# The low part of h formed by VectorE behind its sixth low part of G, in place of by GpSimd

## The edit

GpSimd's `split_h` in the loop is removed (its call for group 0, ahead of the loop, stays). VectorE does the same two subtractions behind its `Glo` of chunk 5, the fifth that it forms in a step and the sixth of the step's eight, ahead of `mask_scores`.

```diff
@@ gpsimd, body
                 if prev is not None:
                     rstd(prev, mv2, mv2_done, ve2, rs2, rs2_steps)
-                if nxt is not None:
-                    split_h(nxt, 1 - p)
@@ vector
+            def split_h(n, p):
+
+                dve.wait_ge(u_ready, KH * (n - 1))
+                for k in range(KD):
+                    dve.wait_ge(h_act, 2 * (KD * n + k) + 2)
+                    nc.vector.tensor_tensor(Hlo[p][:, k, :], hT[:, k, :], Hhi[p][:, k, :].bitcast(F32),
+                                            ALU.subtract).then_inc(h_lo, 1)
@@ vector, body, c == 5
                             w1_lo(l + 1, 2, 5)
                         if first_of_layer(l, i):
                             w2_lo(l, 5, KH)
+                        if nxt is not None:
+                            split_h(nxt, 1 - p)
                         if last is not None:
                             mask_scores(last, group(l, i, 3), layer(l, i, 3))
```

## The program it belongs to

```python
h = jnp.maximum(_layernorm(x), 0.0)
x = x + gnn(h, adj)
# gnn, for each of 3 layers:
scores = leaky_relu(si[:, :, None] + sj[:, None, :] + attn_b[l])   # slope 0.2; masked by adj + I > 0
attn = softmax(scores)
h = layernorm(x + attn @ x, g1[l], beta1[l])
ff = gelu(h @ W1[l] + b1[l]) @ W2[l] + b2[l]                        # W1 256x1024, W2 1024x256
x = layernorm(h + ff, g2[l], beta2[l])
```

## Baseline

| | before |
|---|---|
| time, median of 3 (lowest to highest) | 1283.2 us (1283.05 to 1284.08) |
| the profiled execution: its time, and its span | 1283.45 us, 1281.6 us |
| TensorE matmuls busy | 1234.8 us, 96% |
| VectorE busy | 1150.7 us, 90% |
| ScalarE busy | 1063.8 us, 83% |
| GpSimd busy | 577.8 us, 45% |
| `Hlo` on GpSimd (L364), 96 operations | 139.4 us, 1472 ns mean |
| `Glo` on VectorE (L698), 288 operations | 199.8 us, 694 ns mean |

### Its profile

One profiled execution on the slowest core, in us unless ns is written; L12 is line 12 of the kernel. 1 busy time (PEld: TensorE's weight loads), 2 busy tenths in 40 slices (PEclk: granted clock), 3 DMA queues, 4 the chain that ended last, 5 costly groups with the idle time before them and its releaser, 6 DMA issues.

```text
span 1281.6 us, 26871 instructions
## 1 busy us (share of the span) xinstructions
PE 1234.8 (96%) x7936; PEld 1116.6 (87%) x7936; DVE 1150.7 (90%) x2976; ACT 1063.8 (83%) x1945; POOL 577.8 (45%) x538
## 2 busy tenths in 40 slices
PE   3699999999999999999999999999999999999997
PEld 3588998888889989999999999998999999999996
DVE  6889999999999899989998999899989998998755
ACT  3799989988988888888888888888888888888852
POOL 1444445444544444345344534444545555455543
PEclk9699999999999999999999999999999999999998
DMA  8211111111200004000000000000111121112112
GB/s 214 58 42 51 42 34 41 43 47 33 91 9 9 10 18 119 10 8 16 8 8 8 16 8 9 14 13 9 43 42 48 41 74 49 41 53 61 42 34 82
DMA packets 58475, 51.32 MB, mean 40 GB/s; under 512 B 13616, under 2 KB 51376, under 8 KB 58416
## 3 DMA queue, kind: packets, MB, share of 16 engines
q1 hardware_dynamic: 44880, 38.17, 10.1%
q10 hardware_dynamic: 13536, 12.42, 3.5%
HBM read 42.09 MB, written 8.48 MB: 39 GB/s over the span
## 4 chain that ended last, share of the span: by engine, by line
PE 72%; issue 10%; DVE 9%; POOL 4%; ACT 3%; DMA 1%; DVEq 1%; ACTq 0%; POOLq 0%; SPq 0%
PE F L997 32%; PE U L972 31%; PE T L947 5%; PE T L956 2%; DVE junk L585 1%; PE T L940 1%; DVE Glo L698 1%; DVE xs L745 1%; POOL Hlo L364 1%; DVE st L687 1%; DVE xs L737 1%; DVE r L680 1%; POOL rs L346 1%; DMA xs<-in_x_dram 1%; POOL Glo L369 1%
## 5 line engine op out<-in xcount | busy, mean ns | idle before, releaser
L997 PE MATMUL F<-W2hi,Ghi 128*128 128x256 f32 x1536 | 443.5, 289 | 6.7 <-DVE W2lo L758 6.0
L997 PE MATMUL F<-W2lo,Ghi 128*128 128x256 f32 x1536 | 429.2, 279 | 0.0
L997 PE MATMUL F<-W2hi,Glo 128*128 128x256 f32 x1536 | 428.8, 279 | 0.0
L494 ACT ACTIVATE G<-U,b1c 128x512 f32<-128x512 f32 x384 | 264.3, 688 | 155.2 <-PE U L972 141.3
L369 POOL TENSOR_TENSOR Glo<-G,Ghi 128x512 fp32r<-128x512 f32 x96 | 135.2, 1408 | 422.4 <-ACT Ghi L496 422.4
L997 PEld LDWEIGHTS F<-W2hi,Ghi 128*128 128x128 f32 x1536 | 290.4, 189 | 23.0 <-DVE W2lo L758 7.5
L997 PEld LDWEIGHTS F<-W2lo,Ghi 128*128 128x128 f32 x1536 | 290.5, 189 | 13.2
L997 PEld LDWEIGHTS F<-W2hi,Glo 128*128 128x128 f32 x1536 | 289.7, 189 | 0.0
L698 DVE TENSOR_TENSOR Glo<-G,Ghi 128x512 fp32r<-128x512 f32 x288 | 199.8, 694 | 88.0 <-ACT Ghi L496 87.5
L496 ACT ACTIVATE Ghi<-U,b1c 128x512 fp32r<-128x512 f32 x384 | 263.2, 685 | 0.0
L972 PE MATMUL U<-Hhi,W1hi 128*128 128x512 f32 x768 | 244.9, 400 | 7.7 <-ACT Ghi L496 5.2
(11 more groups left out here) (79 smaller groups left out, 1807.5 us busy)
## 6 DMA issues: line engine op xcount, KB each, us to landing
t<-sj_dram ACTq DMA_DIRECT2D x46, 256.0 KB, 3.1
xs<-in_x_dram SPq DMA_DIRECT2D x16, 512.0 KB, 4.2
xin<-in_x_dram SPq DMA_DIRECT2D x16, 512.0 KB, 3.8
out_dram<-xs SPq DMA_DIRECT2D x15, 512.0 KB, 4.6
adjin<-in_adj_dram SPq DMA_DIRECT2D x16, 256.0 KB, 2.9
W1raw<-in_L_gnn_W_dram SPq DMA_DIRECT2D x3, 1024.0 KB, 8.5
W2raw<-in_L_gnn_W_dram SPq DMA_DIRECT2D x3, 1024.0 KB, 9.1
rows<-in_L_gnn_attn_w_dram SPq DMA_DIRECT2D x3, 256.0 KB, 6.3
```

What stands on the lines that cost most here:

```text
L494: nc.scalar.activation(G[:, c % 2, :], U[:, c % 2, :], ACT.Gelu, bias=b1c[:, l, c:c + 1]).then_inc(gelu_done, 1)
L997: last = nc.tensor.matmul(F[:, p, b, d0:d0 + D], g[:, toks], w[:, c, :], start=(c == 0 and q % PER == 0 and at_ == 0), stop=(c == KH - 1 a ...
```

## Timing with the edit

Slower: a run takes 0.73% more time than it did.

| | before | after |
|---|---|---|
| time, median (lowest to highest) | 1283.1 us (1282.1 to 1284.1), 4 runs | 1292.8 us (1291.5 to 1294.5), 4 runs |
| ratio, 95% interval | | 1.0073 (1.0061 to 1.0086) |
| the profiled execution: its time, and its span | 1283.45 us, 1281.6 us | 1291.46 us, 1289.6 us |
| `Hlo` in the loop | GpSimd, 1.3 us each | VectorE, 0.64 us each |
| GpSimd busy | 577.8 us | 442.2 us |

The account below looks back on a forecast made before the run. The prediction took TensorE to bound layers 1 and 2 and VectorE layer 0. Layer 0's +2, 0 in layers 1 and 2 and about +1.8 at the boundaries made +4 us: 1287 us, range 1282 to 1293.

Parts of the forecast that it names:

- TensorE sets the pace in layers 1 and 2 and VectorE in layer 0, so the change costs in layer 0: Layers 1 and 2: TensorE's 25.26 us period leaves VectorE gaps, cost 0; layer 0: VectorE 96% busy, cost +2 us.
- The two subtractions cost 1.2 us a group: VectorE, each group: two added subtractions of 0.68 us, 0.60 between starts, so 1.2 us.
- The mask's wait of 1.0 us beside GpSimd vanishes: Layer 0, VectorE's mask beside GpSimd's work on h: 1.65 us against 0.66 at shortest, about 1.0 us regained.
- Net 0.2 us in each of 12 groups of layer 0 (1.2 paid, 1.0 given back), in all +2: Layer 0's VectorE-limited groups: 1.2 - 1.0 = 0.2 us each, 2.4 us, some swallowed by gaps, so +2.
- The first step counted like the others: Start of layer 0: no term of its own, only the 0.2 us a group taken for 12 groups.
- +0.9 us at each of two layer boundaries: Layer boundaries: chain through VectorE's normalisation and later work, 1.2 us added, 0.3 back; about +1.8 us in all.
- The rival: low G of chunk 5 comes sooner and half of layer 0's excess returns, 1281 us: Layer 0: ScalarE's low G 1.0 us sooner, about half of 12 x 0.43 us back; no separate chance given.
- The forecast direction: Whole kernel: slower, by over 0.2% with chance 0.60.

## Review

### Why it came out slower, and where the prediction was right and wrong

The main cause: GpSimd's low part of G of chunk 7 began to run into VectorE's of chunk 6, which is called the clash below. In the changed kernel VectorE has 1.2 us more to do between its low parts of G of chunks 5 and 6. Chunk 5 itself comes 1.0 us sooner behind the mask's start, so ScalarE, which no longer waits 0.8 us for it, finishes chunk 7 sooner, and GpSimd takes it up while VectorE is still in `mask_scores`, which puts the mask on the scores. Before, GpSimd began 0.48 us behind VectorE's chunk 6 in the step that was compared. Now, in every second step of the steady part of layer 0, and in the first step, it begins 0.17 to 0.30 us ahead of it, and VectorE's operation takes 1.73 us in place of 0.68. Five such cases are 5.2 us. With one wait added that puts GpSimd's operation behind VectorE's slope, the kernel took 1287.7 us in place of 1292.8; in the kernel before the same wait gained nothing (1284.4 against 1283.4 us). So 5.1 of the 9.6 us are shown to be this. The other 4.5 us are the plain price of the longer row of VectorE work: about 1.2 us in the first step, 2.3 in the eleven steps behind it and 1.0 at the two passages between layers, as the traces show them.

Point by point:

- *TensorE sets the pace in layers 1 and 2 and VectorE in layer 0, so the change costs in layer 0.* Right. The steps of layers 1 and 2 stayed at 25.26 us. With the work moved only in layers 1 and 2, and GpSimd's operation kept back by the same wait, the kernel took 1285.0 us, 0.5 above the kernel before with that wait. The layer 0 part, clash left out, is 1287.7 - 1285.0 = 2.7 us.
- *The two subtractions cost 1.2 us a group.* Right: 1.28 us for the pair, 1.2 from start to start.
- *The mask's wait of 1.0 us beside GpSimd vanishes.* Right: 1.65 became 0.68 us, and in layers 1 and 2 the last normalisation step went from 2.34 to 1.67. With VectorE's subtractions for h cut to 8 of 512 columns the steps of layer 0 fell from 25.61 to 25.31 us, so that wait had been worth something. The Trainium skill has the rule behind it (SBUF — State Buffer, section "SBUF: two separate sides"): VectorE and GpSimd share a pair of ports as an exclusive lock, and a VectorE operation with two inputs from SBUF, beside a GpSimd operation that reads SBUF, blocks it or is blocked for a whole instruction. By that rule both the wait that went and the ones that came are the same thing, and the durations agree: 1.65 and 1.73 us against 0.68. The traces differ from it in one place: `mask_scores` has two inputs from SBUF too, and GpSimd's operation began 0.27 us ahead of its recorded end (260.21 against 260.48 us) and still took only 0.06 us more than alone.
- *Net 0.2 us in each of 12 groups of layer 0 (1.2 paid, 1.0 given back), in all +2.* Right only for the steps without a clash: seven of them grew by 1.2 us, 0.18 each. **This is the step that failed**: the prediction credited the contention that the change takes away, and did not ask where VectorE's shifted row of work would meet the GpSimd work that stays. The four other steps, each with VectorE's chunk 6 held up by GpSimd, grew by 1.2 to 1.4 us.
- *The first step counted like the others.* It doesn't. Its mask took 0.66 us before too. Two other VectorE operations gave back 2.0 us of waiting there, but ahead of a point where VectorE waits for ScalarE, so that was worth nothing. The 1.2 us stand in full, beside a clash of 1.05, and the step grew by 2.25 us.
- *+0.9 us at each of two layer boundaries.* Mis-sized: +0.5 each (52.8 and 52.9 us became 53.3 and 53.4).
- *The rival: low G of chunk 5 comes sooner and half of layer 0's excess returns, 1281 us.* Chunk 5 did come sooner, and ScalarE's wait of 0.8 us for it went. But ScalarE's exponentials, which wait for VectorE's maximum at the end of the longer row, took its place: 2.4 us of wait in a step with a clash, 1.2 in one without, 0.7 before.

The sum of what the traces show, in the profiled executions: 2.25 (first step) + 6.1 (eleven steps) - 0.2 (the rest of layer 0) + 1.0 (two boundaries) = 9.2 us. The spans differ by 8.0, and VectorE's second input arrives 1.2 us sooner in the kernel after, which makes the same 9.2. The prediction had +4; add the clashes and it would have been +9. The forecast direction held. The range held by 0.2 us (1292.8 of 1293) and by luck, as the clashes were no part of it. The 1287 us forecast is about what the kernel takes with the clashes kept out, partly by luck too, since a boundary term too large stood for the first step that was missing.

What stays open: why GpSimd gets in when it begins 0.17 us or more before chunk 6 and not when the two begin within 0.04 us of each other; and, for the kernel with the work moved only in layers 1 and 2 and no wait added, whether each of its four runs of 1287.5 us or more had the hold-up and the fall of TensorE's clock that the one profile of it shows.

### What to carry to other kernels

When work is moved from GpSimd to VectorE, the contention of the operation that goes is only half of the sum: list the GpSimd operations that stay, and see which VectorE operations they will meet once both rows have shifted. A GpSimd operation with slack can be put beside VectorE work that reads PSUM or has one input from SBUF, by a wait on the operation ahead of that; here such a wait gave back 5.1 us. And price the first step and the passages between stages by their own rows: what is given back in the steady part may never have been lost there, or be given back ahead of a point where the engine waits for another one.

### What the runs showed of the hardware

- In the changed kernel GpSimd stayed out through two VectorE operations that followed without a gap (2.47 us for an operation that takes 1.3), not only until the end of the one that was running. It isn't always so: with the work moved only in layers 1 and 2, one GpSimd operation began during VectorE's chunk 6 (867.20 us), got in ahead of the slope behind it and held that up (1.78 us for 0.68). The wait lies in the duration that the trace gives, not in its idle time.
- A few tenths of a microsecond in who begins first decided 1.05 us: 0.17 to 0.30 us ahead of VectorE's chunk 6 GpSimd got in, within 0.04 us of it it stayed out. In steady layer 0 the two orders took turns, step by step.
- VectorE operations that read one input from PSUM beside a running GpSimd operation weren't stretched (the residual, 1.65 us for its four beside it and away from it), nor was the maximum (1.07 us), which has one input from SBUF.
- TensorE's clock fell to 1.2 GHz about 1 us behind the end of a pause in three profiles: of 2.1 us (work moved only in layers 1 and 2), of 1.9 us (the same with the wait, in the first step) and of 2.7 us (the subtractions behind the maximum). In the last of these it stayed at 2.4 GHz behind another pause of 2.7 us. In the first, two matmul groups took 2.93 in place of 1.68 us and 2.20 in place of 1.40: a hold-up of 1.1 us on VectorE was followed by 2 us more on TensorE.
